# Plain stores of the summed blocks, and accumulating scatters for the experts' results

## What was changed

- The `sums` table in HBM goes, with its fill, its scatters and its loads. `sums` is now a tile in SBUF; once a block's shared result is added (`add_shared`), SyncE stores the block to `out` with a plain transfer.
- `best_rows` loses the 256 floats of the row's sum (2,064 to 1,040 bytes a row).
- The experts' results are scaled on VectorE (`tensor_scalar` for `scalar_tensor_tensor`) and scattered into `out` with `compute_op=ALU.add`, in both halves; GpSimd waits for all stores before the first and for all scatters of the first half before the second half.
- In a step of the block stage GpSimd sends the best rows before the second `x_plus_c` and the second rows behind it, and waits no more for `add_shared`.
- In a step ScalarE makes the decay before `inner_hi`, and gates and state parts ahead of all four `h2`; VectorE scans ahead of the last two Newton operations and makes the state rest ahead of the statistics of the next block.

```diff
-            fill(sums, 0, D, sums_filled)
+            def store(b, m):
+                wait_apart(sp, shared_added, 2 * b + 2)
+                sp.dma_start(out_blocks[:, b, :, :], sums[:, J * m:J * m + J, :]).then_inc(stored[m], W)
...
+            with sp.Fori(2, B // 4) as i:
                 for m in range(4):
+                    store(4 * i + m - 6, (m + 2) % 4)
                     load_x(4 * i + m, m, i)
                     load_expert(4 * i + m - 4)
             for e in range(B - 4, B):
                 load_expert(e)
+            for b in range(B - 6, B - 1):
+                store(b, b % 4)
...
             for i in range(2):
+                if i == 1:
+                    store(B - 1, (B - 1) % 4)
...
-                        load_sums(8 * i + 4 * g + m, 4 * g + m, at[2 * m:2 * m + 2])
... ScalarE, half
-                if tail:
-                    inner_hi(k - 1, 1)
                 if front:
                     act.wait_ge(ab_done, f + 1)
                     ...
                     act.activation(states[:], misc[0:N, :], ACT.Tanh).then_inc(decay_ready, 1)
+                if tail:
+                    inner_hi(k - 1, 1)
                 expert_hi(2)
-                if back:
-                    act.wait_ge(newton, NEWTON * (s + 3))
-                    h2(0)
-                    h2(1)
                 if front:
                     gates_out(0)
                     act.wait_ge(scanned, f + 1)
                     ...
                     states_out(0)
                     states_out(64)
                 if back:
-                    h2(2)
-                    h2(3)
+                    act.wait_ge(newton, NEWTON * (s + 3))
+                    ...
+                    for j in range(J):
+                        h2(j)
... VectorE, half
                     newton_op(s + 2, p, 9)
-                stats(0)
-                odds_total, newton_op 10, stats(1), newton_op 11
                 if front:
                     dve.wait_ge(decay_ready, f + 1)
                     dve.tensor_tensor_scan(states[:], states[:], misc[32:32 + N, :], 0.0,
                                            ALU.mult, ALU.add).then_inc(scanned, 1)
+                newton_op 10, odds_of, newton_op 11, state_parts rest, odds_total, stats(0), stats(1)
... VectorE, experts
-                if second:
-                    dve.wait_ge(sums_in[r], 2 * W * (n - HALF // 16 + 1))
-                    ins = dve.scalar_tensor_tensor(y[:, r, h, :], (gu, dn)[r % 2][:, h * D:(h + 1) * D], row[:, at:at + 1],
-                                                   row[:, 0:D], ALU.mult, ALU.add)
+                    ins = dve.tensor_scalar(y[:, r, h, :], (gu, dn)[r % 2][:, h * D:(h + 1) * D],
+                                            ring[:, 2 * r + h, at:at + 1], None, ALU.mult)
... GpSimd, half
                 if tail:
-                    for j in range(2 if last else J):
-                        send_second(j)
+                    for j in range(J):
+                        send_best(j)
                 if front:
                     x_plus_c(1)
                 if tail:
-                    wait_apart(pool, shared_added, 2 * k - 1)
-                    send_best(0)
-                    send_best(1)
-                    wait_apart(pool, shared_added, 2 * k)
-                    send_best(2)
-                    send_best(3)
+                    for j in range(J):
+                        send_second(j)
... GpSimd, experts
-                rows, size = (out_rows, T) if second else (sums, ROWS)
                 for h in range(2):
                     pool.indirect_dma_start(
-                        out=rows, out_offset=bass.IndirectOffsetOnAxis(ap=target[:, r, h:h + 1], axis=0),
-                        in_=y[:, r, h, :], in_offset=None, bounds_check=size - 1,
+                        out=out_rows, out_offset=bass.IndirectOffsetOnAxis(ap=target[:, r, h:h + 1], axis=0),
+                        in_=y[:, r, h, :], in_offset=None, compute_op=ALU.add, bounds_check=T - 1,
                         oob_is_err=False).then_inc(by_sent[r], W)
...
-            wait_apart(pool, sums_filled, 2 * W)
+            for m in range(SLOTS):
+                wait_apart(pool, stored[m], W * B // SLOTS)
             eight_pairs(0, 0, False)
             with pool.Fori(1, HALF // 16) as i:
                 eight_pairs(i, 0, False)
+            for r in range(RING):
+                wait_apart(pool, by_sent[r], 2 * W * HALF // 16)
             with pool.Fori(HALF // 16, HALF // 8) as i:
                 eight_pairs(i, HALF // 16, True)
```

More of the change, by code:

```diff
@@ L43, in preln_gated_scan_and_routed_experts @@
     RING = 8
-    META0, H2, META1, ROW = D, D + 4, 2 * D + 4, 2 * D + 8
+    META0, H2, META1, ROW = 0, 4, D + 4, D + 8
     assert D == KC * P and F == P and D == 2 * F and E == B and E % 2 == 0 and GU == 2 * D and B == 16
@@ L49, in preln_gated_scan_and_routed_experts @@
     second_rows = nc.dram_tensor("second_rows", (ROWS, ROW - H2), F32, kind="Internal").ap()
-    sums = nc.dram_tensor("sums", (ROWS, D), F32, kind="Internal").ap()
     x_blocks = x.rearrange("b (j p) d -> p b j d", p=P)
+    out_blocks = out.rearrange("b (j p) d -> p b j d", p=P)
     out_rows = out.rearrange("b s d -> (b s) d")
@@ L73, in preln_gated_scan_and_routed_experts @@
         chosen_sum = sb("chosen_sum", [P, J, TOP, E], BF16)
-        slot0 = sb("slot0", [P, 2, J], I32)
+        slot = sb("slot", [P, 2, TOP, J], I32)
         result_row = sb("result_row", [P, J], I32)
@@ L133, in preln_gated_scan_and_routed_experts @@
         odds_sum = sb_a("odds_sum", [P, J])
+        sums = sb_a("sums", [P, SLOTS * J, D])
         part_a.close()
@@ L242, in preln_gated_scan_and_routed_experts @@
         filled = sem("filled")
-        sums_filled = sem("sums_filled")
+        stored = [sem(f"stored{i}") for i in range(4)]
         rows_in = [sem(f"rows_in{i}") for i in range(8)]
-        sums_in = [sem(f"sums_in{i}") for i in range(8)]
         bt_done = sem("bt_done")
@@ L339, in _ @@
             wait_apart(sp, bias_ready, 3)
-            with sp.Fori(1, B // 4) as i:
+            for b in range(4, 8):
+                if b >= 6:
+                    store(b - 6, b - 6)
+                load_x(b, b - 4, 1)
+                load_expert(b - 4)
+            with sp.Fori(2, B // 4) as i:
                 for m in range(4):
+                    store(4 * i + m - 6, (m + 2) % 4)
                     load_x(4 * i + m, m, i)
@@ L366, in load_second @@
                     sp.dma_start(ring[:, 2 * r + h, H2:ROW], second_rows[bass.ds(at[h], P), :]).then_inc(rows_in[r], W)
-            def load_sums(q, r, at):
-                for h in range(2):
-                    sp.dma_start(ring[:, 2 * r + h, 0:D], sums[bass.ds(at[h], P), :]).then_inc(sums_in[r], W)
             for i in range(2):
+                if i == 1:
+                    store(B - 1, (B - 1) % 4)
                 at = starts_of(8 * i)
@@ L385, in _ @@
             n = HALF // 16
[L386 to L395, removed]
+            with sp.Fori(n, 2 * n) as i:
                 for g in range(2):
@@ L727, in h2 @@
                 def h2(j):
-                    row = ring[:, J * m + j, :]
-                    normalise(row[:, H2:META1], row[:, 0:D], j, h2_ready)
+                    normalise(ring[:, J * m + j, H2:META1], sums[:, J * m + j, :], j, h2_ready)
                 def states_out(q):
@@ L763, in half @@
                 if back:
-                    h2(2)
-                    h2(3)
+                    act.wait_ge(newton, NEWTON * (s + 3))
+                    if known(k, SLOTS):
+                        act.wait_ge(sent0[m], W * J * n)
+                        act.wait_ge(sent1[m], W * J * n)
+                    for j in range(J):
+                        h2(j)
                 if xn_next:
@@ L966, in y_sum @@
                     if g == 0 and known(f, SLOTS):
-                        dve.wait_ge(sent0[mf], W * J * nf)
-                        dve.wait_ge(sent1[mf], W * J * nf)
+                        dve.wait_ge(stored[mf], W * nf)
                     at = J * mf + 2 * g
-                    dve.scalar_tensor_tensor(ring[:, at:at + 2, 0:D], gate_t[:], 0.5, x_c[:],
+                    dve.scalar_tensor_tensor(sums[:, at:at + 2, :], gate_t[:], 0.5, x_c[:],
                                              ALU.mult, ALU.add).then_inc(x1_ready, 1)
@@ L976, in y_stats @@
                         wait_apart(dve, ln2_moments, J * f - J + j + 1)
-                    dve.bn_stats(raw2[:, j, :], ring[:, J * mf + j, 0:D]).then_inc(ln2_raw, 1)
+                    dve.bn_stats(raw2[:, j, :], sums[:, J * mf + j, :]).then_inc(ln2_raw, 1)
                 def y_means(j):
@@ L989, in add_shared @@
                     dve.wait_ge(dn_done, J * (k - 1) + 2 * g + 2)
-                    two = ring[:, J * mt + 2 * g:J * mt + 2 * g + 2, 0:D]
+                    two = sums[:, J * mt + 2 * g:J * mt + 2 * g + 2, :]
```

(65 more changed lines are left out.)

## What the kernel has to compute

```python
def attn(x):                                   # x: layernormed
    a = tanh(x @ WA.T); b = x @ WB.T           # 16 states
    g = sigmoid(x @ Wg.T + bg); dx = x @ WD.T + bD
    hs = scan(h = a_t * h + b_t)               # along the 512 rows of a block
    return (hs @ WC.T) * g + dx * (1 - g)

def ffn(x):                                    # x: layernormed, 8192 rows
    shared = silu(x @ shared_gate_w) * (x @ shared_up_w) @ shared_down_w
    p = softmax(x @ router_w); best two of 16 experts, with their p
    routed = sum over the two: (silu(x @ g_e) * (x @ u_e)) @ d_e * p_e
    return routed + shared

x = x + attn(layernorm(x))
out = x + ffn(layernorm(x))
```

## The kernel as it stood

| | before |
|---|---|
| time, median of 3 (lowest to highest) | 733.57 us (732.45 to 734.18) |
| profiled execution, its time / its span | 735.12 us / 733.3 us |
| busy, PE / DVE / ACT / POOL | 85% / 72% / 44% / 57% |
| TensorE clock granted, mean | 0.938 |
| DMA: MB moved, HBM read / written | 109.69 MB, 58.37 / 54.85 MB |
| chain that ended last: PE / issue / POOL / DVE / ACT / DMA | 41 / 17 / 16 / 13 / 7 / 3% |

### One profiled run, no edit

How to read it: one execution, slowest core, us unless ns; L and a number is a source line. 1 busy time by engine, 2 the same in 40 slices (tenths; PEclk the granted TensorE clock), 3 DMA queues, 4 the chain that set the end, 5 groups by cost and what they waited for, 6 DMA issues and landing times.

```text
span 733.3 us, 16924 instructions
## 1 busy us (share of the span) xinstructions
PE 622.3 (85%) x4404; PEld 571.1 (78%) x4405; DVE 525.2 (72%) x1570; ACT 320.0 (44%) x647; POOL 418.3 (57%) x529
## 2 busy tenths in 40 slices
PE   2689899899888898998989574998999969999993
PEld 1578798788877887988878453888988869988892
DVE  8748878788787787887787673576767646766772
ACT  4355455535553564455554520433334333433440
POOL 4212765476556555755576633366666746767765
PEclk9978999999999899999999766999999999999997
DMA  8901331343133133561121206477776648787870
GB/s 253 333 20 36 138 102 67 109 139 100 67 112 138 36 116 122 178 218 52 66 88 74 76 35 208 160 235 237 235 234 231 202 126 251 236 238 236 244 218 19
DMA packets 77916, 109.69 MB, mean 150 GB/s; under 512 B 11495, under 2 KB 54813, under 8 KB 77862
## 3 DMA queue, kind: packets, MB, share of 16 engines
q1 hardware_dynamic: 61990, 66.84, 30.5%
q0 software_dynamic: 15872, 42.24, 15.3%
HBM read 58.37 MB, written 54.85 MB: 154 GB/s over the span
## 4 chain that ended last, share of the span: by engine, by line
PE 41%; issue 17%; POOL 16%; DVE 13%; ACT 7%; DMA 3%; POOLq 1%; SPq 1%; DVEq 1%; ACTq 0%
PE zv L415 14%; PE dn L415 6%; POOL best_rows L1402 6%; PE tr L409 5%; POOL second_rows L1396 5%; PE zv L457 3%; PE gu L415 3%; ACT ring L673 2%; POOL x_c L1387 2%; PE cb L415 2%; DVE shift L891 2%; PE cb L409 1%; PE misc L555 1%; DVE rstd L898 1%; ACT xn L673 1%
## 5 line engine op out<-in xcount | busy, mean ns | idle before, releaser
L415 PE MATMUL zv<-w_hi,bx 128*128 x640 | 126.0, 299 | 0.0
L457 PE MATMUL zv<-wgd,xT 128*128 128x256 f32 x768 | 117.6, 308 | 0.0
L1466 POOL DMA_INDIRECT sums<-y,target x80 | 78.9, 986 | 52.8 <-DVE y L1282 26.9
L457 PEld LDWEIGHTS zv<-wgd,xT 128*128 128x128 f32 x768 | 106.8, 201 | 2.1
L1466 POOL DMA_INDIRECT out<-y,target x80 | 78.9, 986 | 44.8 <-issue 22.3
L415 PEld LDWEIGHTS zv<-w_hi,bx 128*128 128x128 f32 x640 | 95.9, 194 | 4.7
L1387 POOL TENSOR_TENSOR x_c<-xs,x_c 128x512 f32<-128x512 f32 x32 | 41.4, 1294 | 86.2 <-ACT x_c L719 85.7
L409 PE MATMUL tr<-ident,ring 128*128 128x128 f32 x448 | 67.1, 279 | 24.9 <-issue 13.0
L1266 DVE TENSOR_TENSOR bx<-tr,bx 128x512 fp32r<-128x512 f32 x80 | 55.3, 691 | 37.9 <-ACT bx L840 25.6
L1402 POOL DMA_INDIRECT best_rows<-ring,slot x64 | 70.3, 1099 | 18.8 <-issue 17.0
L840 ACT ACTIVATE bx<-tr 128x512 fp32r<-128x512 f32 x79 | 47.2, 598 | 77.1 <-PE tr L409 77.1
(11 more groups left out here) (197 smaller groups left out, 1471.5 us busy)
## 6 DMA issues: line engine op xcount, KB each, us to landing
ring<-best_rows SPq DMA_DIRECT2D x80, 258.0 KB
ring<-second_rows SPq DMA_DIRECT2D x80, 130.0 KB
ring<-sums SPq DMA_DIRECT2D x80, 128.0 KB, 3.0
xs<-in_x SPq DMA_DIRECT2D x16, 512.0 KB, 4.0
best_rows<-fill_rows SPq DMA_DIRECT2D x2, 2064.0 KB, 15.9
second_rows<-fill_rows SPq DMA_DIRECT2D x2, 1040.0 KB, 11.4
raw_w<-in_gate_w SPq DMA_DIRECT2D x16, 128.0 KB
raw_w<-in_up_w SPq DMA_DIRECT2D x16, 128.0 KB
```

Source lines behind the costliest of these rows:

```text
L415: last = pe.matmul(dst, lhs(a, c), rhs(b, c), start=m == 0, stop=m == len(steps) - 1)
L457: end = pe.matmul(two[:, h], xT[a][:, c, rows], wgd[b][:, c, at:at + D], start=False, stop=at == 0 and h == 1 and (a, b, c) == (1, 0, KC - 1))
L1466: pool.indirect_dma_start(out=rows, out_offset=bass.IndirectOffsetOnAxis(ap=target[:, r, h:h + 1], axis=0), in_=y[:, r, h, :], in_offset=N ...
```

## Forecast, written ahead of the run

It took the block step as bound by nearly full TensorE and a loop through GpSimd, and the steady experts by TensorE at 3.15 us a pair. Sum: 733.6 - 13 - 5.5 - 6 + 1 = 710 us, between 694 and 727 us.

## On the chip

The edit cost 4.8% of the run time.

| | before | after |
|---|---|---|
| time, median of 8 (lowest to highest) | 733.25 us (731.43 to 734.53) | 767.7 us (765.56 to 771.89) |
| ratio after / before, 95% interval | | 1.0478 [1.0452, 1.0505] |
| profiled execution, its time / its span | 735.12 / 733.3 us | 772.47 / 770.6 us |
| busy, PE / DVE / ACT / POOL | 85 / 72 / 44 / 57% | 82 / 68 / 42 / 66% |
| DMA: MB moved, HBM read | 109.69 MB, 58.37 MB | 84.53 MB, 37.39 MB |

The kernel became 34.5 us slower, while it moves 25 MB less. First the page after: the chain that ended last by engine and line, then the costliest groups, as in the earlier trace rows.

The account below looks back on a forecast made before the run.

Parts of the forecast that it names:

- the likeliest case of the prediction for the steady experts: Steady expert stage: adding costs the same to issue, so nothing changes; TensorE sets 3.15 us a pair, GpSimd needs about 2.85.
- The strongest counter-case of the prediction: Expert scatters: adding takes GpSimd 0.4 us longer, a pair takes 3.65 us, the kernel 750 us; slower had chance 0.14.
- The other way it named: Expert scatters: reading and writing back holds the ring's slots; also 3.65 us a pair and 750 us; slower had chance 0.14.
- block stage: Decay, scan and gates first shorten the loop through GpSimd by about 0.9 us a step: 13 us over 15 steps.
- transition to the experts: Last best rows skip the shared sum: loads start some 4.5 us earlier, half the bytes save 1 us; 5.5 us gained.
- experts, halfway wait and end: Expert stage: dropped half-way dependence gains about 6 us, the final accumulating scatter costs about 1 us, steady pairs stay unchanged.
- The hole in TensorE's work: Block step: second gates wait 2.64 us for ScalarE; the first gate could start some 1.9 us earlier; hole alone worth 28 us.
- a loop through GpSimd: Block step: x_c, four scatters, second x_c, statistics through xn limit the gain to about 0.9 us a step, 13 us of 28.
- The wait half-way: Half-way through the experts: landing scatter of sums and their load, 2.25 and 2.24 us, go; about 6 us with issue.
- The last scatter: Kernel end: it waits for an accumulating scatter instead of a plain one, about 1 us longer.

## Review

### Why the kernel became slower, and why the prediction missed it

**The main cause: an adding scatter takes GpSimd 0.57 us longer, and GpSimd had less than that to spare.** A scatter with `compute_op=ALU.add` took 1,555 ns of GpSimd where the plain one takes 986 ns. A pair of tiles needs two of them. With plain scatters GpSimd needs 2.67 us for a pair where nothing holds it, and TensorE's pace is 3.15 us; with 2 x 0.57 us more, GpSimd needs 3.81 us and sets the pace. TensorE then waits for loaded rows (56.7 us from 460 us on, 1.5 us before), and these loads wait for the slots that a landed scatter frees. With `compute_op` alone taken out of the changed kernel, it took 711.4 us instead of 767.7 us; put alone into the last 80 scatters of the old kernel, it made 762.3 us of 733.4 us. In the traces GpSimd's scatters of the changed kernel run from 455.1 to 765.2 us, 3.90 us a pair over 79.5 pairs with the loop ends and the halfway wait; without the addition from 451.2 to 701.5 us, 3.15 us a pair.

**Not the bytes.** With rows a quarter as long the adding scatter stayed at 1,555 ns and the time at 769.3 us, though the DMA engines' share of busy time went from 0.77 to 0.51 between 500 and 560 us. **Not VectorE.** Its `tensor_scalar`, new in the expert stage, stood in the run at 711.4 us too. **Mostly by scatter, not by row.** With 64 rows instead of 128 the addition still cost 502 ns (1,408 against 906 ns) and the kernel took 745.6 us. What GpSimd does in this time no run shows.

The Trainium skill, in "DMA: Bandwidth & Descriptors", section "SWDGE vs HWDGE vs iDMA", says that accumulating during a transfer goes through GpSimd alone, where a core runs software that works out the descriptors. This case's kernels add only from GpSimd, so no run here shows another way; that the price shows up as GpSimd's own time (1,555 against 986 ns) and doesn't follow the bytes agrees with it.

**The step that failed** is the likeliest case of the prediction for the steady experts: that adding costs the same to issue, so that nothing changes there. It was taken for likely without any row that showed an adding scatter, while the prediction's own numbers gave the threshold: GpSimd at about 2.85 us of 3.15 us a pair would set the pace from 0.15 us more a scatter on, and from about 0.3 us on the 23.5 us that the rest was to gain would be lost (23.5 / 80 = 0.29 us a pair on top of the 0.3). Measured were 0.57 us a scatter, and 2.67 us a pair instead of 2.85, so the threshold lay at 0.24 us. The strongest counter-case of the prediction was this mechanism, priced at 0.4 us more on GpSimd for a scatter and 750 us in all (its 3.65 us a pair was 2.85 plus twice 0.4); "slower" as a whole got a chance of 0.14. Measured was 767.7 us. The other way it named, that reading and writing back would hold the ring, isn't what the runs show: with a quarter of the bytes a scatter landed 0.7 us sooner, and neither the pair nor the kernel became faster.

**The other terms had the right sign, but their sum met the measurement partly by luck.** The prediction's 710 us meets the 711.4 us of the changed kernel with the addition left out; the block stage, however, gave less than priced and the two later stages more:

| term | predicted | kernel without the addition | changed kernel |
|---|---|---|---|
| block stage | -13 | -8.3 | -5.7 |
| transition to the experts | -5.5 | -8.0 | -6.6 |
| experts, halfway wait and end | -5 | -9.4 | +49.6 |

All in us; the two measured columns each compare one execution with one of the kernel before.

- The hole in TensorE's work went as said. Where it waited 2.64 us for the gate, the same matmul now follows without idle time (timeline after, one step):

```profile
210.33 0.59 ACT L741 ACTIVATE states<-misc 16x512 f32<-16x512 f32 x1 [2.11 <-PE misc L414]
...
211.98 0.60 ACT L711 ACTIVATE gate_t<-zv 128x512 f32<-128x512 f32 x1 [0.54 <-PE zv L456]
...
213.44 0.39 PE L451 MATMUL zv<-bias_parts,ones 128*128 128x512 bf16 x1
```

- A block step, which is also a loop through GpSimd, was to become about 0.9 us shorter, and steps at full clock went from 24.2 us to 23.2 us. But five of the 13 steps from the third scan to the 16th (each step has one scan) now have a stretch of 6.8 us at half clock (1.2 GHz), and take about 24.5 us, and a sixth has one of 3.4 us. Before, six of these steps had such a stretch too, but five of them were 3.4 us long. So TensorE was at half clock for some 37 us after and 24 us before (read from the granted clock in slices of 0.4 us), and the mean granted clock was 0.94 and 0.96 (last columns: clock, DMA share, GB/s; before, then after):

```profile
66.00:384.00 318.00, 289.87 (x2002) 264.06 (x2002) 253.06 (x878) 164.83 (x315) 189.13 (x208) 0.96 0.31 106
```

```profile
67.00:378.00 311.00, 299.22 (x2006) 270.35 (x2006) 250.45 (x865) 164.77 (x316) 193.18 (x208) 0.94 0.30 102
```

  So the mechanism was right and its term of 13 us too large: these 13 steps gained 6.9 us here and 6.9 to 11.7 us over the five runs with the changed block stage, which is 0.5 to 0.9 us a step, the clock's part taken off. With only the new order inside a step the old kernel became 7.8 us faster.
- In the transition the first expert transposes no longer wait behind the shared sum: their idle time until rows land fell from 9.31 to 4.39 us (first line before, second after). With only the new order inside a step, it stayed at 9.43 us, so this gain belongs to the new order of the sends, the dropped wait for the shared sum and the smaller rows, which no run parts.

```profile
453.63 1.09 PE L409 MATMUL tr<-ident,ring 128*128 128x128 f32 x4 [9.31 <-DMA ring<-best_rows]
```

```profile
441.31 1.09 PE L408 MATMUL tr<-ident,ring 128*128 128x128 f32 x4 [4.39 <-DMA ring<-best_rows]
```

- The wait half-way, for a landing scatter and a load of its sums, is gone; it was priced at 6 us. Between the last scatter of the first half and the first of the second lay 8.85 us before, 4.27 us with the addition left out and 4.44 us after, so this step itself gave some 4.5 us. No run shows where the rest of the stage's 9.4 us comes from; some 3 us may be spread, since the old expert stage took 279.7 us in one run and 276.8 us in that with the new step order. GpSimd alone still waits there for its own scatters to land (1.74 us after), which costs the kernel because GpSimd now paces it. The last scatter, priced at 1 us longer to the end, was no longer: 6.1 us from its start to the end of the span before, 5.4 us after.

```profile
611.27 0.42 POOL L1447 TENSOR_TENSOR target<-ring,repeats 128x2 int32<-128x2 int32 x2 [1.74 <-DMA out<-y,target]
```

What stays open is why the clock falls as it does in the block stage, and so how much of the 1.0 us a step could be kept. TensorE has a new hole there, 1.14 to 1.17 us idle ahead of the router's matmuls until `h2T` is ready:

```profile
149.55 2.68 PE L554 MATMUL misc<-wrt,h2T 128*128 128x32 f32 x16 [1.17 <-DVE h2T L941]
```

Between the third scan and the 16th this hole stands in seven steps. In six of them the clock fell 1.0 to 2.1 us behind its end (here at 150.6 us), in the seventh it didn't, and in the six steps without the hole it never fell. The old kernel had ten holes of 1.3 us or more there, the 2.64 us ahead of the second gates among them; its clock fell in or within 1.4 us behind six of them, and not at the other four. So hole and fall go together in these traces, but no run took the hole away. The Trainium skill, in "TensorE: Matmul & The Clock Gate", section "HAM oscillation — how this bites in real kernels", tells of a clock that falls over and over because TensorE goes idle between groups; the six falls behind holes agree with it. Why the clock mostly stays down for 6.8 us behind the new, shorter hole, and mostly for 3.4 us behind the old ones, stays open too.

### What to carry to other kernels

Before moving an addition into a scatter, price it on the engine that issues the scatter, not in bytes: here the change without it, with a table, 25 MB and a halfway wait less and the steps reordered, was worth 22 us, and the addition cost 56 us, since GpSimd had less than 0.5 us to spare for the two scatters of a pair. When a change swaps the form of an operation on an engine that is within a few tenths of a microsecond of pacing a stage, and no row shows the new form, the unknown price is the prediction: work out the price at which the result turns, and give the case beyond it its due chance. Most of the addition's price is paid by scatter (502 ns with 64 rows, 570 ns with 128), so cutting the same rows into smaller scatters would make it dearer; that is worked out from these two, and no run tried it, nor a scatter of more rows.

### What the runs showed of the hardware

- The time that an indirect scatter takes of GpSimd depends little on its bytes: the median was 981 ns for 128 rows of 1,024 bytes, 963 ns for the 2,064 bytes of `best_rows` before and 963 ns for their 1,040 bytes after. For 64 rows instead of 128 it was 905 ns. Single scatters of the block stage took up to 1.7 us after, so that their means there are 1,085 and 1,116 ns.
- With the addition it takes 1,555 ns for rows of 1,024 and of 256 bytes, and 1,408 ns for 64 rows of 1,024 bytes.
- The addition raises the number of packets: the software queue had 13,824 packets with plain result scatters and 29,184 with adding ones, 96 more for each of the 160; with 256-byte rows it is 29,184 again. With 64 rows it had 11,264 and 18,944, so 48 more for each. The extra packets halve with the rows, but the extra time only goes from 570 to 502 ns: GpSimd's time doesn't follow the packets.
- From issue to landing, a result scatter of 128 rows of 1,024 bytes took a median of 2.7 us plain and 3.9 us adding, and 3.2 us adding with rows of 256 bytes.
- One kernel's block stage differs between executions: the same code took 306.0 to 310.7 us from the third scan to the 16th in five traces, with 27 to 37 us of it at half clock, and the longest had the most.
